# Loading each adjacency row block in four column parts, one in each head's slot, in a two-layer graph network kernel

## The diff under test

The load of an adjacency block is cut into four DMAs of 512 columns (256 KB each). The parts of block ib+2 are issued in SyncE's slots (ib, 0) to (ib, 3), each behind that slot's low transpose; blocks 0 and 1 are issued in four parts in a row where they were loaded before. The waits for the buffer stand ahead of part 0 alone. VectorE's two waits count four DMAs for each block, so both are for the whole block.

```diff
--- before.py
+++ after.py
@@ -281,7 +281,9 @@
             sp.dma_start(WR[:, :, :], w0.rearrange("(k p) d -> p k d", p=P)).then_inc(w0_in, 16)
             load_x(2)
             load_x(3)
-            sp.dma_start(ADJ[:, 0, :], adj[0:P, :]).then_inc(adj_in[0], 16)
+            for part in range(4):
+                sp.dma_start(ADJ[:, 0, BANK * part:BANK * (part + 1)],
+                             adj[0:P, BANK * part:BANK * (part + 1)]).then_inc(adj_in[0], 16)
 
             def store_x1(b):
                 sp.wait_ge(x1_ready, b + 1)
@@ -295,14 +297,15 @@
                     sp.wait_ge(dst0_spread, 1)
                 sp.dma_start(X1[:, :], x[b * P:(b + 1) * P, :]).then_inc(xres_in, 16)
 
-            def load_adj(ib, parity):
-
-                if ib == 1:
+            def load_adj(ib, parity, part):
+
+                c = slice(BANK * part, BANK * (part + 1))
+                if ib == 1 and part == 0:
                     sp.wait_ge(pieces_ready, 1)
-                else:
+                if past(ib, 2) and part == 0:
                     sp.wait_ge(logits_ready, 4 * ib - 4)
                     sp.wait_ge(mask_rows_ready, ib - 1)
-                sp.dma_start(ADJ[:, parity, :], adj[ib * P:(ib + 1) * P, :]).then_inc(adj_in[parity], 16)
+                sp.dma_start(ADJ[:, parity, c], adj[ib * P:(ib + 1) * P, c]).then_inc(adj_in[parity], 16)
 
             def transpose_hi(u, e):
                 sp.wait_ge(probs_hi_ready, u + 1)
@@ -334,8 +337,8 @@
                     store_x1(ib - 1)
                 if has(u + 2):
                     transpose_lo(u + 2, h % 2)
-                if h == 1 and ib + 2 < NB:
-                    load_adj(ib + 2, parity)
+                if ib + 2 < NB:
+                    load_adj(ib + 2, parity, h)
                 if h == 2:
                     load_residual(ib)
                 if ib == 3 and h == 3:
@@ -361,7 +364,8 @@
             load_dst(2)
             load_dst(3)
             load_dst(0)
-            load_adj(1, 1)
+            for part in range(4):
+                load_adj(1, 1, part)
             transpose_hi(0, 0)
             transpose_lo(0, 0)
             transpose_hi(1, 1)
@@ -882,7 +886,7 @@
                 last.then_inc(h_ready[g], 1)
 
             def mask_rows(b, parity):
-                vec.wait_ge(adj_in[parity], 8 * (b - parity) + 16)
+                vec.wait_ge(adj_in[parity], 64 * (b // 2 + 1))
                 if past(b, 1):
                     vec.wait_ge(mask_packed, b)
                 nc.vector.tensor_scalar(ROW[:, :], ADJ[:, parity, :], 0.0, 2.0 ** (b % GROUP), ALU.not_equal, ALU.mult)\
@@ -1004,7 +1008,7 @@
             def logits(u, ib, h, parity):
 
                 if h == 0:
-                    vec.wait_ge(adj_in[parity], 8 * (ib - parity) + 16)
+                    vec.wait_ge(adj_in[parity], 64 * (ib // 2 + 1))
                 vec.wait_ge(leaky_ready, u + 1)
                 nc.vector.tensor_tensor_reduce(out=E[:, h, :], in0=E[:, h, :], in1=ADJ[:, parity, :],
                                                scale=-1.0, scalar=3.0e38, op0=ALU.add, op1=ALU.min,
```

## The program it belongs to

```python
h = relu(layernorm(x))
ht = (h @ W).reshape(N, 4, 256).transpose(1, 0, 2)
src = einsum('hnd,hd->hn', ht, a[:, :256, 0])
dst = einsum('hnd,hd->hn', ht, a[:, 256:, 0])
e = leaky_relu(src[:, :, None] + dst[:, None, :], 0.01) + adj[None]
x = x + einsum('hij,hjd->hid', softmax(e), ht).mean(axis=0)
h = relu(layernorm(x))
A = (adj != 0)
x = x + A @ (h @ W1 + b1) / A.sum(axis=0)[:, None]
```

## Baseline

| | |
|---|---|
| time, median of 3 | 545.11 us (544.37 to 548.03) |
| the profiled execution | 547.54 us, span 545.6 us, granted TensorE clock 0.978 |
| TensorE matmul busy | 495.3 us (91%) |
| VectorE busy | 439.0 us (80%) |
| ScalarE busy | 417.0 us (76%) |
| DMA queue q1 | 283840 packets, 100.59 MB, 90.0% of 16 engines |
| chain that ended last | ScalarE 24%, TensorE 22%, DMA 18%, VectorE 15%, issue 15% |

### Its profile

The page is one execution under the profiler, slowest core; times in us unless marked ns, Lnnn a source line. Parts: engine busy times, 40 slices in busy tenths (PEclk is TensorE's granted clock), DMA queues, the critical chain, the costliest instruction groups (busy, mean ns, idle before and its releaser), DMA issues.

```text
span 545.6 us, 8034 instructions
## 1 busy us (share of the span) xinstructions
PE 495.3 (91%) x3082; PEld 307.3 (56%) x3082; DVE 439.0 (80%) x641; ACT 417.0 (76%) x338; POOL 46.4 (9%) x52
## 2 busy tenths in 40 slices
PE   7998889796979867989998899998998899999997
PEld 6843335453546434555564565565665456667786
DVE  6558879888979379989898999998989897865141
ACT  3477979898989749989898899997999889711000
POOL 3100000020202020202020002011020202000000
PEclk8799999898999998999999999999999899999999
DMA  8017446999999969999999999999999999996031
GB/s 303 7 79 308 78 77 124 231 202 211 211 221 207 216 118 231 208 220 199 232 195 237 203 219 201 240 195 229 224 209 232 194 208 209 199 194 186 1 117 38
DMA packets 283910, 101.10 MB, mean 185 GB/s; under 512 B 270656, under 2 KB 281040, under 8 KB 281312
## 3 DMA queue, kind: packets, MB, share of 16 engines
q1 hardware_dynamic: 283840, 100.59, 90.0%
q10 hardware_dynamic: 32, 0.01, 0.0%
HBM read 28.58 MB, written 4.10 MB: 60 GB/s over the span
## 4 chain that ended last, share of the span: by engine, by line
ACT 24%; PE 22%; DMA 18%; DVE 15%; issue 15%; SPq 4%; DVEq 0%; ACTq 0%
DMA probs_hi_t<-probs_hi 12%; ACT logits L509 9%; ACT logits L517 7%; ACT probs_hi L525 7%; DVE logits L1009 5%; PE ps_q L715 5%; PE ps_q L764 4%; DVE probs_lo L1018 4%; DMA x<-in_x 3%; PE ps_q L703 3%; PE ps_q L724 3%; PE ps_leaky L764 3%; SPq L311 2%; SPq L317 2%; PE ps_leaky L626 1%
## 5 line engine op out<-in xcount | busy, mean ns | idle before, releaser
L715 PE MATMUL ps_q<-h_w_split,probs_hi_t 128*128 128x512 f16 x1024 | 236.0, 384 | 32.5 <-DMA probs_hi_t<-probs_hi 31.1
L715 PEld LDWEIGHTS ps_q<-h_w_split,probs_hi_t 128*128 128x128 f16 x1024 | 99.8, 99 | 147.8 <-DMA probs_hi_t<-probs_hi 35.9
L1018 DVE SCALAR_TENSOR_TENSOR probs_lo<-logits,small,probs_hi 128x2048 f16<-128x2048 f32 x64 | 150.3, 2349 | 2.1 <-ACT probs_hi L525 1.2
L525 ACT ACTIVATE probs_hi<-logits,small 128x2048 f16<-128x2048 f32 x64 | 127.7, 1995 | 28.5 <-DMA probs_hi_t<-probs_hi 28.4
L1009 DVE CUSTOM_DVE_ANT_0 logits<-logits,adj_rows 128x2048 f32<-128x2048 f32 x64 | 146.2, 2284 | 0.0
L517 ACT ACTIVATE logits<-logits,small 128x2048 f32<-128x2048 f32 x64 | 127.7, 1995 | 12.3 <-DVE small L1009 12.1
L724 PE MATMUL ps_q<-h_w_split,probs_lo_t 128*128 128x256 f16 x1024 | 124.0, 275 | 5.1 <-DMA probs_lo_t<-probs_lo 5.1
L509 ACT ACTIVATE logits<-dst_rows,src_bias 128x2048 f32<-128x2048 f32 x63 | 125.5, 1992 | 0.0
L724 PEld LDWEIGHTS ps_q<-h_w_split,probs_lo_t 128*128 128x128 f16 x1024 | 100.3, 99 | 31.1 <-DMA probs_lo_t<-probs_lo 6.1
L703 PE MATMUL ps_q<-w_split,h_split 128*128 128x512 f16 x192 | 43.3, 379 | 4.5 <-DVE h_w_split L999 4.4
L417 POOL TENSOR_SCALAR small<-small 128x1 f32<-128x1 f32 x16 | 5.5, 344 | 382.9 <-DVE small L1045 382.9
(11 more groups left out here) (134 smaller groups left out, 304.0 us busy)
## 6 DMA issues: line engine op xcount, KB each, us to landing
adj_rows<-in_adj SPq DMA_DIRECT2D x16, 1024.0 KB, 6.5
dst_rows<-dst_scratch SPq DMA_DIRECT2D x4, 1024.0 KB, 5.9
x_all<-in_x SPq DMA_DIRECT2D x4, 512.0 KB, 6.9
x<-in_x SPq DMA_DIRECT2D x16, 128.0 KB, 2.9
out<-out_rows SPq DMA_DIRECT2D x16, 128.0 KB, 1.8
x_scratch<-x SPq DMA_DIRECT2D x15, 128.0 KB, 2.7
w_raw<-in_L_gnn_W SPq DMA_DIRECT2D x1, 1024.0 KB, 8.1
probs_hi_t<-probs_hi SPq DMA_TRANSPOSE x64, 5.0
```

Source lines behind the costliest of these rows:

```text
L525: nc.scalar.activation(PA[:, h % 2, :], E[:, h, :], ACT.Copy, scale=rinv[:, h:h + 1])\
L715: last = nc.tensor.matmul(ACC[parity][:, :], TA[:, e, b, :], H[:, h, b, :], start=(h == 0 and b == 0), stop=False)
L1018: nc.vector.scalar_tensor_tensor(PB[:, h % 2, :], E[:, h, :], rinv[:, h:h + 1], PA[:, h % 2, :], ALU.mult, ALU.subtract).then_inc(probs_lo ...
```

## On the chip

Change in run time: +17.9%.

The changed kernel takes 644.2 us against 544.77 us for the kernel before (medians of four runs each): 1.179 times the time, 95% interval 1.173 to 1.184. Its profiled span is 645.5 us against 545.6.

A forecast was written before the change was run, and what follows sets the result against it. VectorE, ScalarE and the one DMA queue were taken as nearly full, with a late last quarter closing a loop: 14 x 4.1 = 57 us, less a little for vanished waits, so 545.1 + 55 = 600 us, range 572 to 630.

The forecast's parts named there:

- The cause: At a block's first logits: last quarter issued at about 327.1 us, five microseconds after VectorE wanted the whole block.
- VectorE's work in the loop: From a block's first logits to the low part that the last quarter's transpose needs: about 23 us of VectorE work.
- From the low part to the landing: After the low part: issue of the transpose (2.1 us), then the quarter's issue and landing, 6.5 us in all.
- The 25.4: Time per block in the kernel before, in us, from VectorE's row masks: (467.2 - 86.7)/15.
- The give-back: VectorE's waits on the residual rows that vanish, 3 us at 295.25 in one block; a little taken off 57 us.
- the new period of 29.5 us: Time per block once the loop closes, 4.1 us more than 25.4, paid by blocks 2 to 15.
- The other side: VectorE's stall drains the queue, transpose and quarter land within 2 to 3 us, loop 25.4 us; within 1%: chance 0.05.
- Cheaper small loads: On the DMA queue: smaller bursts between transposes leave 543 us, if the loop closes in 25.4 us.

## Review

### Why the prediction had the cause right and the size too small

**The cause.** The forecast was that the last quarter of a block, issued two slots later than the whole block had been, lands after VectorE wants it, and that VectorE's wait closes a loop of low part, transpose, load and logits. It holds. The main cause is that VectorE stands still for the last quarter: its wait for the adjacency rows went from nothing that the lists show to 126.2 us; with all four quarters put back where the single load had been the kernel took 555.49 us, with the single load moved to the last slot and not cut it took 643.28, against 644.2 for the whole change. So the 99 us come from the place of the last load in SyncE's order: behind the two transposes of the last slot. With only the last quarter moved ahead of those two transposes the kernel took 566.76 us.

**VectorE's work in the loop** was put at 23 us from its first logits of a block to the low part whose transpose the last quarter stands behind; it measured 23.0, and is the same in all five kernels with a late quarter or block. This term was right.

**From the low part to the landing** 6.5 us were forecast; 10.7 were measured until the next logits (means of the 14 blocks that the loop covers). This is the step that failed. The sum had the low transpose issued the moment that VectorE had ended the low part. In fact it was issued 4.3 us later (mean of 14). From there on the terms were right: 2.1 us to the issue of the quarter (2.1 forecast), 4.3 us from that to the next logits (4.4 forecast, as what was left of the 6.5). The missed term is 14 x 4.3 = 60 us, more than the whole error of 44. It is partly made up because the stretch that it is compared with was 26.1 us in the kernel before and not 25.4 (14 x 0.7 = 10 us), and by 6 us that came back outside the 14 blocks. The 25.4 came out low because the first of the 15 intervals between row masks that it averages is only 11.1 us long (86.70 to 97.79).

**The missed term stood in the rows of before.** There VectorE ended the low part at 319.05 + 2.35 = 321.40 us, and SyncE issued its transpose at 325.06, 3.7 us later; the mean over the blocks was 5.2. The forecast's loop has no term for this delay and gives no reason for leaving it out. The stall did clear it, but only at the start of a block: in the changed kernel the first low transpose behind the stall was issued 0.2 us behind its low part, the next ones 2.0, 3.4 and, the one that counts, 4.3 us.

**Why the delay is back by the last slot.** SyncE's order takes longer than VectorE's work. Means of the same 14 blocks, in us: how long each of a block's four low transposes is issued behind its low part, the time from the first of these issues to the last, and what SyncE spends in that time on issues of adjacency loads and of the three high transposes.

| kernel | behind the low part | first to last issue | adjacency loads | high transposes |
|---|---|---|---|---|
| before | 1.9, 2.2, 5.7, 5.2 | 20.6 | 0.9 | 10.0 |
| changed | 0.2, 2.0, 3.4, 4.3 | 21.3 | 2.9 | 9.4 |
| whole block in the last slot | 0.2, 1.1, 1.4, 1.5 | 18.6 | 0 | 7.6 |
| last quarter ahead of the last transposes | 0.2, 1.5, 2.8, 4.7 | 21.8 | 3.2 | 10.2 |
| last two quarters in the third slot | 0.2, 1.6, 2.9, 4.7 | 21.8 | 3.2 | 10.1 |
| three quarters in the second slot, one in the last | 0.2, 1.2, 4.3, 4.2 | 21.3 | 1.9 | 9.2 |

VectorE makes the same four low parts within 17.3 us in every kernel with a late load, so 21.3 - 17.3 = 4.0 us of delay build up in the changed kernel. The rows of one block show it. VectorE ends the first of its low parts at 424.93 and the fourth at 442.24:

```profile
422.59 2.34 DVE L1022 SCALAR_TENSOR_TENSOR probs_lo<-logits,small,probs_hi 128x2048 f16<-128x2048 f32 x1
...
439.89 2.35 DVE L1022 SCALAR_TENSOR_TENSOR probs_lo<-logits,small,probs_hi 128x2048 f16<-128x2048 f32 x1
```

SyncE issues from 424.96 on with pauses of 0.1 us at most, and reaches the fourth low transpose at 445.71, 3.5 us late:

```profile
416.28 3.08 SPq L314 DMA_TRANSPOSE probs_hi_t<-probs_hi  x1
424.96 1.80 SPq L320 DMA_TRANSPOSE probs_lo_t<-probs_lo  x1
426.86 1.06 SPq L308 DMA_DIRECT2D adj_rows<-in_adj  x1
428.01 3.07 SPq L314 DMA_TRANSPOSE probs_hi_t<-probs_hi  x1
431.14 0.70 SPq L290 DMA_DIRECT2D x_scratch<-x  x1
431.93 3.16 SPq L320 DMA_TRANSPOSE probs_lo_t<-probs_lo  x1
435.14 0.57 SPq L308 DMA_DIRECT2D adj_rows<-in_adj  x1
435.80 3.10 SPq L314 DMA_TRANSPOSE probs_hi_t<-probs_hi  x1
439.00 1.81 SPq L320 DMA_TRANSPOSE probs_lo_t<-probs_lo  x1
440.85 1.14 SPq L308 DMA_DIRECT2D adj_rows<-in_adj  x1
442.08 0.39 SPq L298 DMA_DIRECT2D x<-in_x  x1
442.56 3.05 SPq L314 DMA_TRANSPOSE probs_hi_t<-probs_hi  x1
445.71 1.87 SPq L320 DMA_TRANSPOSE probs_lo_t<-probs_lo  x1
447.63 1.08 SPq L308 DMA_DIRECT2D adj_rows<-in_adj  x1
```

The windows of the changed kernel over the same block, 6 us each, show the queue (window, us, busy time and count of TensorE, its weight loads, VectorE, ScalarE and GpSimd, granted clock, DMA share, GB/s). VectorE's first logits run from 419.19:

```profile
415.00:421.00 6.00, 5.87 (x39) 3.49 (x36) 1.81 (x1) 0.00 (x0) 0.00 (x0) 1.00 0.97 200
421.00:427.00 6.00, 1.01 (x5) 0.74 (x6) 5.89 (x12) 5.48 (x4) 1.34 (x2) 0.74 0.15 30
427.00:433.00 6.00, 6.00 (x25) 2.77 (x23) 5.69 (x8) 5.23 (x5) 1.56 (x1) 0.69 1.12 187
433.00:439.00 6.00, 6.00 (x41) 3.82 (x40) 5.97 (x8) 6.00 (x5) 0.00 (x0) 1.00 1.11 203
439.00:445.00 6.00, 6.00 (x42) 3.87 (x41) 3.94 (x7) 6.00 (x6) 0.00 (x0) 1.00 0.95 211
445.00:451.00 6.00, 6.00 (x41) 3.79 (x39) 0.00 (x0) 0.89 (x1) 0.00 (x0) 1.00 1.02 197
```

Behind the quarter SyncE can issue only the next high transpose (416.28). The low transpose that follows needs a low part that VectorE makes after the stall, so nothing is issued until 424.96 and the queue runs dry (0.15 of its time busy in the second window). The Trainium skill, "DMA: Bandwidth & Descriptors", section "Anatomy of one DMA — SWDGE (gpsimd) path", notes that a wait on a semaphore happens on the issuing sequencer ahead of dispatch, not in the DMA engines. The trace agrees for SyncE: the first quarter of the next block, whose buffer was free, stood behind the awaited low transpose in SyncE's order and was issued only at 426.86.

The same view with the last quarter ahead of slot 3's transposes; the first logits run from 391.48, and the two transposes behind the quarter keep the queue full over the stall and the restart:

```profile
388.00:394.00 6.00, 5.00 (x35) 3.25 (x34) 2.48 (x5) 2.87 (x4) 0.00 (x0) 1.00 0.99 228
394.00:400.00 6.00, 5.04 (x30) 2.40 (x28) 5.93 (x9) 5.70 (x4) 2.05 (x2) 1.00 1.00 189
400.00:406.00 6.00, 6.00 (x42) 3.87 (x42) 5.93 (x12) 5.53 (x5) 0.86 (x1) 1.00 1.03 208
```

Over the 14 stretches the queue's share is 106.7% of 26.1 us before, 84.1% of 33.7 us after, and 100.3% of 28.1 us in this kernel (the shares add overlapping packet times, so they can pass 1):

```profile
q1 hardware_dynamic: 233492, 75.79, 106.7%
```

```profile
q1 hardware_dynamic: 247585, 77.87, 84.1%
```

```profile
q1 hardware_dynamic: 243485, 76.88, 100.3%
```

(the DMA view of the kernel before, of the changed one, and of the one with the quarter ahead of the transposes, each over its 14 stretches). The products are 27.9, 28.3 and 28.2 us: the queue's work for a block is the same in all, and the time that the change adds is time without work for it. The dry queue does not make the delay of the last low transpose, though: with the last quarter ahead of the transposes the queue stays full, and the delay is 4.7 us. TensorE does not make it there either: the granted clock was 0.976, and SyncE's list of waits behind the first block has none for TensorE. In the changed kernel that list has 11.5 us of such waits, 0.8 us for a block.

**The give-back** for waits on the residual rows was right in kind: 24.8 us of VectorE's idle time before, none in the list after. In the sum it was counted twice, by about 2 us: the 23 us of work start behind such a wait, so the new period of 29.5 us had already left it out.

**The other side** that the prediction named, a queue drained by the stall so that transpose and quarter follow the low part within 2 to 3 us, did not come about: the next logits came 10.7 us behind it. The stall drained the queue, but ahead of the first low transpose of the block and not of the last. Cheaper small loads did not either: with the cut alone the kernel took 555.49 us against 548.69, so the cut costs about 7 us where the block is in time. In the last slot the cut makes no difference that these runs show (1.179 against 1.174 times the kernel before): the transpose is issued later (4.3 against 1.5 us behind the low part), and the smaller load lands sooner (4.3 against 6.5 us from issue to logits).

**What stays open.** Why the last low transpose trails by 1.5 us with the block uncut and by 4.3 us with it cut is settled only in part. From the first low transpose to the last, SyncE spends 2.9 us on issues of quarters that the uncut block does not have there, and 1.8 us more on the high transposes (9.4 against 7.6); shorter low transposes and shorter waits for other engines take some of it back. But the time of the quarters' own issues is not all of it: with three of them in one row their issues took 1.9 us, and the last transpose still trailed by 4.2. That their transfers ahead of the last slot hold up SyncE's transposes, where the uncut block's transfer comes wholly behind, fits all rows but was only argued. How much the lower granted clock adds was not measured by itself.

### What to carry to other kernels

In a loop whose one DMA queue is nearly full, a load's place in the issue order is its landing time: before moving it, compare the time of its last needed issue with the time at which its consumer asks, and read in the trace how far the issuing engine already trails the producers ahead of it. Count that lag as a term of the loop unless a run shows it gone: here the stall cleared it for the first transpose of a block, and it was back by the last. A consumer that waits for all parts of a cut load gained nothing here from the early parts. A stall in front of work that feeds the same queue was followed by a dry queue; what that second part costs was not measured by itself.

### What the runs showed of the hardware

The granted TensorE clock fell to 0.74 and 0.69 of 2.4 GHz, a mix of the levels 2.4 and 1.2 GHz, in the 12 us around and behind the stretch in which TensorE was busy for 1.01 of 6 us, and was back at 1.00 in the next window. Over the whole span it was 0.894 against 0.978 before, and TensorE's busy time for the same matmuls 534.3 against 495.3 us. A load of 256 KB landed 4.2 us after its issue (median of the changed kernel's 64), one of 1 MB 6.5 us (median of 16): a quarter of the bytes took about two thirds of the time. SyncE itself is held by issues: a high transpose took 3.1 us of it (median in the changed kernel), a quarter of a block 1.0 us.
